# First token tiles of the windowed stack turned, split and projected during the last global step

## The diff under test

Three things are done in the first block instead of the second. In the last global step TensorE transposes the four tiles of the first sequence at once; ScalarE and VectorE take the high and the low part of all four, half of the partitions at a time; and TensorE projects unit 0's queries (after the last `mix`) and keys (after the last `output_pair`), which stay in two banks of PSUM over the barrier. `early(n)` leaves the transposes, high parts and splits of units 0, 2, 4 and 6 out of the second block. The tokens lie in a buffer that both blocks share with the global weights' high part. All other calls keep their order; some numbers of `keep_busy` matmuls change.

```diff
@@ global_attention, TensorE
+            def turn_first():
+                pe.wait_ge(norm.done, NORM_STEPS)
+                for j in range(NT):
+                    ins = nc.tensor.transpose(m_ps[:, j * P:(j + 1) * P], H[:, j * NB, :], ident[:])
+                ins.then_inc(first_turned, 1)
+
+            def project_first(i):
+                if i == 0:
+                    pe.wait_ge(first.w_ready, 3)
+                    pe.wait_ge(first_low, 2)
+                    pe.wait_ge(first_zeroed, 2)
+                cols = slice(i * S, (i + 1) * S)
+                high, low = (part[:, 0, 0:P] for part in (first.high, first.low))
+                nc.tensor.matmul(pt_ps[:, i, :], high, first.w_high[:, cols], start=True, stop=False)
+                nc.tensor.matmul(pt_ps[:, i, :], high, first.w_low[:, cols], start=False, stop=False)
+                nc.tensor.matmul(pt_ps[:, i, :], low, first.w_high[:, cols], start=False, stop=True)\
+                    .then_inc(first_projected, 1)
...
                 turn(K - 1, 2, 1)
+                if K == G:
+                    turn_first()
                 next_keys(K - 1)
                 turn(K - 1, 3, 0)
...
                 mix(K - 1, 3)
+                if K == G:
+                    project_first(0)
...
             output_pair(NPAIR - 1)
+            project_first(1)
+            pe.wait_ge(first_projected, 2)
@@ global_attention, ScalarE: after take_even(K - 1, 3), if K == G
+            def take_first():
+                act.wait_ge(first_turned, 1)
+                for rows, at in ((LO, 0), (HI, 1)):
+                    nc.scalar.activation(first.high[rows, 0, at:at + S], m_ps[rows, :], ACT.Copy).then_inc(first_high, 1)
@@ global_attention, VectorE: after take_odd(K, 3), if K == G - 1
+            def lower_first():
+                for i, (rows, at) in enumerate(((LO, 0), (HI, 1))):
+                    dve.wait_ge(first_high, i + 1)
+                    nc.vector.tensor_tensor(first.low[rows, 0, at:at + S], m_ps[rows, :],
+                                            first.high[rows, 0, at:at + S].bitcast(F32), ALU.subtract)\
+                        .then_inc(first_low, 1)
@@ windowed_stack
+    def early(n):
+        return n < TILES and n % NB == 0
+    def turns(n):
+        return n + 1 - min(n // NB + 1, NT)
...
             def turn_tokens(n, free=None, at=0):
-                if not 0 <= n < U:
+                if not 0 <= n < U or early(n):
                     return
...
@@ windowed_stack, TensorE's order
-            turn_tokens(0)
-            keep_busy(7, s_ps[:, 0, :])
-            project_queries(0)
-            keep_busy(14, s_ps[:, 0, :])
-            turn_tokens(1, hT_split, 2)
-            project_keys(0)
-            keep_busy(6, s_ps[:, 0, :])
-            project_values(0, q_sined, 1)
+            turn_tokens(1)
+            keep_busy(9, s_ps[:, 0, :])
+            project_values(0)
             project_queries(1, v_copied, 1)
-            turn_tokens(2, hT_split, 4)
-            project_keys(1, k_sined, 1)
+            project_keys(1)
...
-            turn_tokens(4, oT_ready, 1)
...
-            turn_tokens(6, oT_ready, 3)
+            keep_busy(4, m_ps[:].rearrange("p g t -> p (g t)"))
@@ windowed_stack, ScalarE's order
-            take_tokens(0)
             square_queries(0)
...
-            take_tokens(2)
...
-            take_tokens(4)
...
-            take_tokens(6)
@@ windowed_stack, VectorE's order
-            for part in (hT_high, hT_low):
-                nc.vector.tensor_scalar(part[DH:P, :, 0], ident[DH:P, 0:NB], 0.0, None, ALU.mult)\
-                    .then_inc(zeroed_tokens, 1)
...
-            split(0)
...
-            split_tokens(2)
...
-            split_tokens(4)
...
-            split_tokens(6)
```

More of the change, by code:

```diff
@@ L95, with global_attention @@
     scale_rope: object
-def global_attention(nc, ctx, X, H, norm, mean, rstd, ident, dist, gb, prob, wqkv, xnT, wo, loaded, side):
+class FirstUnits(NamedTuple):
+    high: object
+    low: object
+    w_high: object
+    w_low: object
+    w_ready: object
+    qk: object
+    w_global: object
+def global_attention(nc, ctx, X, H, norm, mean, rstd, ident, dist, gb, prob, wqkv, xnT, wo, loaded, side, first):
     def sb(name, shape, dt=F32):
@@ L116, in global_attention @@
     xl = sb("xl", [P, NB, S], F32R)
-    wh = sb("wh", [P, 3 * NH * DH], F32R)
+    wh = first.w_global
     wl = sb("wl", [P, 3 * NH * DH], F32R)
@@ L134, in global_attention @@
     sc_ps = ps("sc_ps", [P, SC_BANKS, S])
-    pt_ps = ps("pt_ps", [P, 2, S])
+    pt_ps = first.qk
     o_ps = ps("o_ps", [P, S])
@@ L167, in global_attention @@
     x_added = sem("x_added")
+    first_turned, first_high, first_low = sem("first_turned"), sem("first_high"), sem("first_low")
+    first_zeroed = sem("first_zeroed")
+    first_projected = sem("first_projected")
     C, HALF = NH * DH, S // 2
@@ L551, in _ @@
                 take_even(K - 1, 3)
+                if K == G:
+                    take_first()
                 next_exponential(K, 3, 1)
@@ L666, in stack_step, with zero_first @@
                 stack_norm(nc, dve, norm, X, H, 0, i)
+            def zero_first():
+                for part in (first.high, first.low):
+                    nc.vector.tensor_scalar(part[DH:P, :, 0], ident[DH:P, 0:NB], 0.0, None, ALU.mult)\
+                        .then_inc(first_zeroed, 1)
+            def lower_first():
[4 more added lines that the diff above has]
+                        .then_inc(first_low, 1)
             normalise(0)
@@ L690, in _ @@
                 take_odd(K, 2)
+                if K == G - 1:
+                    zero_first()
                 stack_step(K, 2)
@@ L697, in _ @@
                 take_odd(K, 3)
+                if K == G - 1:
+                    lower_first()
                 stack_step(K, 3)
@@ L709, in _ @@
             dve.wait_ge(x_added, NB * NT)
+            dve.wait_ge(first_low, 2)
+            dve.wait_ge(first_zeroed, 2)
 def rsqrt_step(dve, bufs, x, floor, plus, i):
@@ L776, in stack_norm, with windowed_stack @@
     ins.then_inc(norm.done, 1)
-def windowed_stack(nc, ctx, X, H, norm, XH, kT, V, V_even, hT_high, hT_low, ident, mask, layers, out_dram):
+def windowed_stack(nc, ctx, X, H, norm, XH, kT, V, V_even, hT_high, hT_low, qk_ps, ident, mask, layers, out_dram):
     def sb(name, shape, dt=F32):
@@ L822, in windowed_stack @@
     corner = sb("corner", [P, P])
-    q_ps = ps("q_ps", [P, S])
-    k_ps = ps("k_ps", [P, S])
+    q_ps, k_ps = (qk_ps[:, i, :] for i in range(2))
     s_ps = ps("s_ps", [P, 2, S])
@@ L1171, in tokens_split @@
             def tokens_split(n):
-                pe.wait_ge(hT_split, 2 * n + 2)
-                if not unit(n)[1]:
-                    pe.wait_ge(zeroed_tokens, 2)
+                if not early(n):
+                    pe.wait_ge(hT_split, 2 * turns(n))
             def project_queries(n, free=None, at=0):
-                if not 0 <= n < U:
+                if not 0 < n < U:
                     return
                 released(free, at)
+                if n == 1:
+                    pe.wait_ge(q_sined, 1)
                 tokens_split(n)
@@ L1183, in project_keys @@
             def project_keys(n, free=None, at=0):
-                if not 0 <= n < U:
+                if not 0 < n < U:
                     return
                 released(free, at)
+                if n == 1:
+                    pe.wait_ge(k_sined, 1)
+                    pe.wait_ge(k_copied, 1)
                 tokens_split(n)
@@ L1193, in project_values @@
                 released(free, at)
+                if n == 0:
+                    pe.wait_ge(q_sined, 1)
                 tokens_split(n)
@@ L1355, in _ @@
             project_queries(2, v_copied, 2)
-            turn_tokens(3, hT_split, 6)
+            turn_tokens(3, hT_split, 2)
             project_keys(2, kT_ready, 1)
-            keep_busy(9, pt_ps[:])
+            keep_busy(11, pt_ps[:])
             project_values(2, q_sined, 3)
@@ L1367, in _ @@
             scores(1, biased_done, 8)
-            mix(0, hT_split, 8)
+            mix(0, hT_split, 4)
             turn_queries(2, q_sined, 4)
             project_out(0)
-            turn_tokens(4, oT_ready, 1)
             turn_keys(2, k_sined, 4)
@@ L1378, in _ @@
             project_queries(4, v_copied, 4)
-            mix(1, hT_split, 10)
-            keep_busy(3, m_ps[:].rearrange("p g t -> p (g t)"))
+            mix(1, oT_ready, 1)
+            keep_busy(4, m_ps[:].rearrange("p g t -> p (g t)"))
             turn_probs(2, 0, pt_copied, 4)
@@ L1389, in _ @@
             project_queries(5, qT_ready, 4)
-            mix(2, hT_split, 12)
+            mix(2, hT_split, 6)
             scores(3, biased_done, 24)
-            turn_tokens(6, oT_ready, 3)
+            keep_busy(4, m_ps[:].rearrange("p g t -> p (g t)"))
             turn_queries(4, q_sined, 6)
@@ L1401, in _ @@
             turn_probs(3, 1, pt_copied, 7)
-            mix(3, hT_split, 14)
```

(43 more changed lines are left out.)

## The computation

```python
x = x + global_attn(layernorm(x), ...)   # inner layernorm, 16 heads of 64, full 512x512 scores with a distance bias
x = x + local_stack(layernorm(x), ...)   # 2 layers, below
# each layer, per sequence of 512 tokens, dim 128:
h = shift_token(x)                       # second half of the channels comes from the token before
q, k, v = split(h @ wqkv)                # 8 heads of 64
q, k = l2norm(q) * q_scale, l2norm(k) * k_scale
q, k = rotary_xpos(q, k)
x = x + local_attention(q, k, v) @ wo    # windows of 64 tokens, each sees itself and the one before
h = layernorm(shift_token(x)) ...
a, g = split(h @ w1 + b1)
x = x + (a * gelu(g)) @ w2 + b2
```

## The kernel as it stood

| | |
|---|---|
| median of 3 runs | 441.2 us |
| the profiled execution's own time | 442.66 us |
| its span on the slowest core (core 7) | 440.8 us |
| spans of the 8 cores | 437.7 to 440.8 us, median of either die 438.5 and 438.4 |
| busy share of the span | PE 91%, DVE 77%, ACT 71%, POOL 37% |
| 246 to 252 us: busy us of 6.00 | PE 5.47, DVE 1.11, ACT 0.60, POOL 0 |
| 256 to 260 us: busy us of 4.00 | PE 4.00, DVE 3.55, ACT 0.60, POOL 0.83 |
| 264 to 268 us: busy us of 4.00 | PE 3.31, DVE 3.69, ACT 2.48, POOL 4.00 |
| 280 to 310 us: busy us of 30.00 | PE 27.00, DVE 28.68, ACT 26.34, POOL 28.24 |
| granted clock column, every stretch asked for | 1.00 |

### Its profile

One profiled execution on the slowest core, in us unless ns is written; L12 is line 12 of the kernel. 1 busy time (PEld: TensorE's weight loads), 2 busy tenths in 40 slices (PEclk: granted clock), 3 DMA queues, 4 the chain that ended last, 5 costly groups with the idle time before them and its releaser, 6 DMA issues. The chain is left out here.

```text
span 440.8 us, 10007 instructions; the slowest of 8 cores (437.7 to 440.8 us)
## 1 busy us (share of the span) xinstructions
PE 401.8 (91%) x3253; PEld 283.9 (64%) x3253; DVE 340.4 (77%) x1180; ACT 311.1 (71%) x840; POOL 161.9 (37%) x157
## 2 busy tenths in 40 slices
PE   0799989999999999999999888899899998999997
PEld 0355656666666657655656466677787787877775
DVE  4277857778777587669873479999999999999864
ACT  1487757678667585657763126888999999999752
POOL 0650015000000000000000049899979797989530
DMA  5402212222100111011100002111101020201211
GB/s 153 133 1 84 46 38 65 62 60 57 33 15 20 49 49 37 13 49 48 40 26 10 24 2 50 27 30 31 26 14 39 3 60 3 61 3 37 56 25 37
DMA packets 21747, 17.83 MB, mean 40 GB/s; under 512 B 11028, under 2 KB 16064, under 8 KB 21696
## 3 DMA queue, kind: packets, MB, share of 16 engines
q1 hardware_dynamic: 21696, 17.19, 14.6%
HBM read 11.94 MB, written 0.59 MB: 28 GB/s over the span
## 5 line engine op out<-in xcount | busy, mean ns | idle before, releaser
L584 DVE CUSTOM_DVE_ANT_0 biased<-sc_ps,dist 128x512 f32<-128x512 f32 x128 | 83.9, 684 | 17.1 <-PE sc_ps L307 17.0
L495 ACT ACTIVATE prob<-biased,negmax 128x512 f32<-128x512 f32 x128 | 91.3, 719 | 2.8 <-DVE negmax L584 2.8
L525 ACT ACTIVATE PT<-pt_ps 128x512 f32<-128x512 f32 x64 | 37.9, 592 | 59.0 <-PE pt_ps L323 55.6
L323 PE MATMUL pt_ps<-ident,prob 128*128 128x128 f32 x512 | 68.6, 275 | 2.2 <-DVE PT L632 1.3
L323 PEld LDWEIGHTS pt_ps<-ident,prob 128*128 128x128 f32 x512 | 58.1, 140 | 14.9 <-issue 4.7
L973 POOL MEMSET w_kT<- 128x512 f32 x1 | 0.5, 525 | 177.6 <-POOLq L188 177.6
L632 DVE COPY PT<-pt_ps 128x512 f32<-128x512 f32 x64 | 44.1, 689 | 26.9 <-PE pt_ps L323 25.1
L344 PE MATMUL o_ps<-PT,V 128*64 128x512 f32 x256 | 59.9, 601 | 1.2 <-DVE PT L632 0.8
L1590 ACT ACTIVATE w_prob<-w_biased,w_negmax 128x128 f32<-128x128 f32 x128 | 49.8, 395 | 6.0 <-DVE w_negmax L1828 5.9
L1028 POOL TENSOR_TENSOR w_prob<-w_prob,w_rinv 128x512 f32<-128x512 f32 x32 | 33.7, 1054 | 18.9 <-DVE w_rinv L1837 18.9
L344 PEld LDWEIGHTS o_ps<-PT,V 128*64 128x64 f32 x256 | 16.4, 136 | 32.5 <-issue 21.0
(11 more groups left out here) (216 smaller groups left out, 970.9 us busy)
## 6 DMA issues: line engine op xcount, KB each, us to landing
Rs<-r_rows SPq DMA_DIRECT2D x32, 128.0 KB, 2.9
w_V_even<-w_V SPq DMA_DIRECT2D x28, 128.0 KB, 2.3
r_rows<-rinvT SPq DMA_DIRECT2D x64, 1.0 KB
l_rope<-in_c_rope_dram SPq DMA_DIRECT2D x2, 512.0 KB, 4.2
xnT<-in_L_ffn_wqkv_dram SPq DMA_DIRECT2D x3, 256.0 KB, 3.1
spare_third<-in_L_ffn_wqkv_dram SPq DMA_DIRECT2D x3, 256.0 KB, 3.0
l_w<-in_L_ffn_w_dram SPq DMA_DIRECT2D x2, 341.0 KB
X<-in_x_dram SPq DMA_DIRECT2D x2, 256.0 KB, 3.5
```

Source lines behind the costliest of these rows:

```text
L323: ins = nc.tensor.transpose(pt_ps[:, h, q * P:(q + 1) * P], prob[:, g % 2, NT * h + q, k * P:(k + 1) * P], ident[:])
L495: nc.scalar.activation(prob[:, g % 2, i, :], biased[:, n % BIASED, :], ACT.Exp, bias=negmax[:, n % 16:n % 16 + 1], scale=-1.0, accum_out=s ...
L525: nc.scalar.activation(PT[:, 0, n % PTN, :], pt_ps[:, 0, :], ACT.Copy).then_inc(pt_copied[0], 1)
L584: nc.vector.tensor_tensor_reduce(out=biased[:, n % BIASED, :], in0=sc_ps[:, n % SC_BANKS, :], in1=dist[:, c:c + S], scale=slope(head), sca ...
```

## Measured

The kernel needs nearly the same time, 0.47% more.

| | before | changed |
|---|---|---|
| median | 441.52 us (14 runs) | 443.44 us (14 runs) |
| ratio to before, 95% interval | | 1.0047 [1.0033, 1.0061] |
| the profiled execution's own time | 442.66 us | 442.14 us |
| its spans, 8 cores: slowest, median | 440.8, 438.4 us | 440.2, 439.3 us |
| mean granted TensorE clock of a core, profiled execution | 0.996 to 1.000 | 0.992 on all 8 |

The kernel became 0.47% slower, about 2.1 us by the ratio (the medians differ by 1.9 us).

A forecast was written before the change was run, and what follows sets the result against it. VectorE's chain (unit 0's split, then the second sequence's norm) was taken to set the pace at the second block's start. Terms -0.8, -0.6 and -0.6 sum to -2.0 us; with a partly absorbed low clock, 440.2 us, range 438.4 to 442.1.

The forecast's parts named there:

- counter-case: Start of second block: TensorE idles from about 254.8 to 259.9, the clock may fall to 1.2 GHz, costing 1.5 to 2 us.
- likeliest case: Low clock somewhat likelier than not on some core, part of its cost absorbed before VectorE needs unit 1's queries; 440.2 us.
- The start on VectorE: Second block's opening: the second sequence's norm no longer waits for unit 0, beginning near 254.8 instead of 255.95, 1.15 us earlier.
- The barrier: End of first block: the keys' three matmuls follow the last output product and move the barrier by about 0.35 us.
- The start as a whole: Opening of the second block: earlier norm (1.15 us) against later barrier (about 0.35 us), together -0.8 us.
- Three splits out of the second block: Later splits, 0.61 us each, leave with their high parts: unit 2's gives -0.6 us, units 4 and 6, counted half, -0.6.
- The clock's cost: Second block's start: at 1.2 GHz nine matmuls take about 3.8 us instead of 2.1, delaying the values; 1.5 to 2 us.
- The clock as a somewhat likelier than not event on some core: TensorE's idling of about 5 us at the second block's start was held somewhat likelier than not to bring 1.2 GHz.
- The worst case of 442.3 us: Low clock's worst cost carried to the end on the slowest core, with nothing gained from units 4 and 6: 442.3 us.

## Afterwards

### Why the prediction was wrong

The main cause: after the change TensorE has no work while VectorE makes the second sequence's norm, from 250.7 to 256.6 us on core 2, and its granted clock falls to 0.50, the 1.2 GHz level. The mean clock was 0.991 or 0.992 on every core of every one of the 14 runs, where the kernel before had none below 0.995. With 21 unread matmuls put into that gap and nothing else altered, the kernel went from 443.44 to 440.95 us, and its ratio to the kernel before from 1.0047 to 0.9987; this kernel is the one meant below by "with the clock held up". By mean core span the low clock costs 2.1 us (439.85 less 437.77; by the two ratios it would be 2.6 us), against a gain of 0.7 us that is left without it (438.44 less 437.77).

The prediction named this mechanism as its counter-case but went by a likeliest case in which the cost was partly absorbed. It forecast a gain of 1.0 us; by mean core span there was a loss of 1.4. About half of that difference comes from the gain, which was 0.7 us where 2.0 had been added up, and about half from the clock, which cost 2.1 us where about 1 had been counted. Point by point:

**The start on VectorE, forecast 1.15 us earlier: right.** The norm starts 1.14 us earlier after the opening (0.48 against 1.62), and VectorE's sine of unit 0's queries (`w_q_sin`) 0.92 us earlier, 1.05 with the clock held up.

**The barrier, forecast 0.35 us later: right in kind, slightly small.** The opening came 0.39 us later after the last scaled output, and 0.51 us later counted from the first block's first scores, so 0.1 us was lost earlier in the first block. With the keys projected after the barrier the 0.39 us went back to nothing. The start as a whole was forecast at -0.8 us; 1.05 earlier and 0.51 later make -0.5.

**Three splits out of the second block, forecast 1.2 us: wrong, the step that failed in the gain.** With the clock held up, unit 0's first score came only 0.2 us further ahead than the sine had been (1.25 against 1.05 us), not 0.6: VectorE, rid of unit 2's split, stood 0.28 us waiting for TensorE's scores. Units 4 and 6 gave nothing. GpSimd, whose program the change does not touch, was 1.25 us ahead at its operations up to 32 us after the opening and 1.0 us ahead from 34 us to 158 us, a steady lead through nearly all of both layers. Taking work off VectorE and ScalarE there moved no end. The quarter of a microsecond was lost at 32 to 34 us: on all 8 cores of each kernel with the change, VectorE stands 0.26 us there before a reduction (`w_root` from `w_ss`), with nothing in the profile that it waits for, and on no core of the kernel before. With the clock held up GpSimd then waits 0.21 us for VectorE's `w_rinv`. Why VectorE pauses stays open.

**The clock's cost, forecast 1.5 to 2 us and partly absorbed: right in the delay of the values, wrong in the absorption, the step that failed in the cost.** Two parts add up. The nine unread matmuls took 4.19 us instead of 2.31, and unit 0's values started 1.34 us later than with the clock held up (9.43 against 8.09 us), where the prediction's own times give 1.3 (264.0 less 262.7). From there to the first score came 0.87 us more. Of these, about 0.1 us had been added when VectorE started to scale unit 0's keys, and 0.74 us is that scaling, which the prediction did not have: the delay let GpSimd's `w_k_cos` start 0.18 us before it instead of 0.29 us after it, and it took 1.64 us instead of 0.90. At the high clock GpSimd waited in `w_k_cos` (1.73 us instead of 1.28); at the low clock it waited as well, one operation later (`w_q_cos` 1.71 us instead of 1.28), so the swapped order gave nothing back. The Trainium skill, SBUF — State Buffer, section "Who interferes with whom", says that a VectorE instruction with two SBUF inputs contends with a GpSimd instruction that reads SBUF, that the port pair they share is an exclusive lock, and that the order of issue decides which of them blocks. The traces agree: VectorE's 1.64 us begin at 265.21 and run 0.55 us past the end of `w_k_cos` at 266.30; with the clock held up, its 0.90 us begin at 264.11 and run 0.56 us past the end of the GpSimd operation before `w_k_cos`, at 264.45, and `w_k_cos` is then the longer one. Nothing was absorbed before unit 1's queries: the changed kernel's first score is 2.2 us behind that of the changed kernel with 21 unread matmuls put in, and GpSimd stays 2.2 us behind for the next 140 us. Only after 158 us from the opening did the changed kernel win back about 0.8 us against the kernel before, by the median core of the profiled execution, the fastest of its 14 runs.

**The clock as a somewhat likelier than not event on some core: too low.** It came on all 8 cores in all 14 runs. The idle stretch was counted as about 5 us from 254.8, though the keys' matmuls were said to end at 254.2, which makes it 5.7; it measured 5.8 to 5.9 us on the 8 cores. In the kernel before, the 21 unread matmuls in that gap hold up the clock: leaving just those out of it lowered the clock to a mean of 0.988 on all 8 cores and cost 0.27% [0.11%, 0.44%]. The Trainium skill, TensorE: Matmul & The Clock Gate, section "What's actually happening", says that the clock has two levels and follows how busy the array has recently been. The 0.50 and 1.00 of the stretches here agree.

**The sum.** Forecast -0.8 - 1.2 + a partly absorbed clock. Measured by mean core span: +1.4, of which +0.5 in the first block and the rest, about +0.9, in the second. The time of the slowest core rose by more (about 2.1 us): the slowest core's lead over the mean core grew from 1.6 to 2.0 us, which covers 0.4 us of it, and the mean spans of the kernel before are from later runs whose median was 0.2 us higher (441.75 against 441.52 us). The worst case of 442.3 us does not come out of the prediction's own terms either: 441.2 - 0.8 - 0.6 + 2.0 is 441.8.

### What to carry to other kernels

Matmuls whose results nobody reads are part of a schedule: when a change moves real work out of a stretch, work out first what TensorE does there now, and refill the gap before judging the change. Price a low clock by everything queued behind the slowed matmuls, and check which of two engines now comes first where both work at the same time: here the order alone took one VectorE instruction from 0.90 to 1.64 us. Work taken off an engine that only waits for another one afterwards is worth nothing, however full that engine looks in the averages: here 1.2 us forecast from three splits shrank to 0.2 us and then to nothing.

### What the runs showed of the hardware

- A gap of 5.8 to 5.9 us on TensorE (8 cores of the profiled execution) brought the low clock, and the mean clock was 0.991 or 0.992 on all 112 core-runs. In the kernel before without its 21 unread matmuls it was 0.988 to 0.992 on all 80, although single transposes and three projections lay in the stretch. In the changed kernel the granted clock rose again near 261 us, after TensorE had been at work since 256.6.
- The kernel before itself had a mean clock of 0.995 or 0.996 on 60 of 168 core-runs, and the changed kernel kept busy on none of 80.
- An order swapped by some tenths of a microsecond between VectorE and GpSimd changed one VectorE instruction from 0.90 to 1.64 us; GpSimd's own wait of about 0.45 us (1.73 less 1.28) did not go away with it but moved to its next operation (1.71).
